# Two unit products of the second node stage, issued in another order on TensorE

## The diff under test

In TensorE's list the first unit product moves from the start of a trip (lag 1) to the end of the trip before (lag 0), ahead of the second `turn_outer`; and the sixth unit product changes places with `turn_a`, so that it stands directly behind the fourth table.

```diff
-            pipeline(pe, NBLK, 4, units(0, 1) + tables(0, 1) + units(2) + [(0, turn)] + units(3, 4) + tables(2) +
-                     [(0, aggregate)] + tables(3) + [(0, turn_a)] + units(5) + [(2, linear)] + units(6) +
-                     [(1, lambda s: turn_outer(s, 0))] + units(7) + [(1, lambda s: turn_outer(s, 1))])
+            pipeline(pe, NBLK, 4, units(1) + tables(0, 1) + units(2) + [(0, turn)] + units(3, 4) + tables(2) +
+                     [(0, aggregate)] + tables(3) + units(5) + [(0, turn_a)] + [(2, linear)] + units(6) +
+                     [(1, lambda s: turn_outer(s, 0))] + units(7) +
+                     [(0, lambda s: unit(s, 0)), (1, lambda s: turn_outer(s, 1))])
```

## The computation

```python
# x0, y0: n x 64 scalars; x1, y1: n x 32 x 3 vectors (x of the node, y the aggregate)
out0 = (einsum('eu,ev,uvw->ew', x0, y0, w000) + INV_SQRT3 * einsum('euk,evk,uvw->ew', x1, y1, w110)) / sqrt(fan0)
out1 = (einsum('eu,evk,uvw->ewk', x0, y1, w011) + einsum('euk,ev,uvw->ewk', x1, y0, w101)) / sqrt(fan1)
```

## Baseline

| | before |
|---|---|
| time, median of three runs | 5202.66 us (5169.92 to 5212.86) |
| the profiled execution's own time | 5194.72 us |
| its span | 5192.9 us |
| granted TensorE clock, mean of the span | 0.902 |
| busy in the span: TensorE, VectorE, ScalarE, GpSimd | 78%, 78%, 61%, 69% |

### Its profile

The page is one execution under the profiler, slowest core; times in us unless marked ns, Lnnn a source line. Parts: engine busy times, 40 slices in busy tenths (PEclk is TensorE's granted clock), DMA queues, the critical chain, the costliest instruction groups (busy, mean ns, idle before and its releaser), DMA issues. The chain is left out here.

```text
span 5192.9 us, 98501 instructions
## 1 busy us (share of the span) xinstructions
PE 4044.3 (78%) x23796; PEld 2711.8 (52%) x23797; DVE 4032.1 (78%) x9126; ACT 3185.5 (61%) x12361; POOL 3575.1 (69%) x3468
## 2 busy tenths in 40 slices
PE   4444444445999999999998777777777689999998
PEld 3333333334888888888886432233322245544444
DVE  5667777665988888888897677777777688889888
ACT  0111111113988888888896666666666577778777
POOL 1777777776666665666663477777777677778777
PEclk9777777776999999999999899999999998889988
DMA  9333333333333333333352233333333700000000
GB/s 347 105 116 117 121 118 114 114 117 91 111 104 106 104 106 101 106 105 105 102 100 41 94 105 109 105 105 110 105 105 110 89 8 5 4 4 5 4 5 5
DMA packets 276613, 470.87 MB, mean 91 GB/s; under 512 B 93671, under 2 KB 173800, under 8 KB 276168
## 3 DMA queue, kind: packets, MB, share of 16 engines
q0 software_dynamic: 116816, 245.30, 17.9%
q1 hardware_dynamic: 143800, 186.07, 12.0%
q10 hardware_dynamic: 15552, 34.71, 1.8%
HBM read 373.55 MB, written 92.28 MB: 90 GB/s over the span
## 5 line engine op out<-in xcount | busy, mean ns | idle before, releaser
L1111 POOL DMA_INDIRECT e_u<-u_table,e_rec x928 | 956.6, 1031 | 551.9 <-DVE e_v L1293 308.5
L1782 PE MATMUL m_p_q<-m_q,m_onehot 128*128 128x512 f32 x1856 | 902.0, 634 | 319.4 <-DVE mix_sum L1827 240.7
L1720 POOL DMA_INDIRECT m_q<-x_table,m_rec x928 | 903.2, 973 | 300.6 <-issue 268.9
L743 POOL DMA_INDIRECT records<-b_stage,b_islot x832 | 842.7, 1013 | 363.8 <-issue 250.4
L1782 PEld LDWEIGHTS m_p_q<-m_q,m_onehot 128*128 128x128 f32 x1856 | 354.2, 200 | 866.5 <-issue 699.7
L2087 ACT ACTIVATE f_prod<-f_p_u,f_agg 128x64 f32<-128x64 f32 x3136 | 687.6, 410 | 174.6 <-PE f_p_u L2000 163.8
L1827 DVE TENSOR_TENSOR mix_sum<-mix_sum,m_p_q 128x512 f32 x928 | 635.7, 685 | 161.3 <-DVE mix_sum L1827 43.9
L766 ACT COPY b_stage<-b_features 128x256 f32<-128x256 f32 x208 | 84.3, 405 | 933.5 <-DMA records<-b_stage,b_islot 894.8
L1736 ACT ACTIVATE m_q<-m_q,m_rec 128x160 f32<-128x160 f32 x928 | 320.9, 416 | 401.7 <-DMA m_q<-x_table,m_rec 401.4
L2000 PE MATMUL f_p_u<-f_w,f_x_t 64*128 64x512 f32 x784 | 476.3, 726 | 30.4 <-ACT f_prod L2087 28.5
L1137 PE MATMUL e_p_v<-w1e,e_ea_t 65*128 x1856 | 460.7, 393 | 29.6 <-issue 26.4
(11 more groups left out here) (337 smaller groups left out, 9538.8 us busy)
## 6 DMA issues: line engine op xcount, KB each, us to landing
b_line_b<-edge_lines SPq DMA_DIRECT2D x52, 1024.0 KB
records<-b_pad_rec ACTq DMA_DIRECT2D x1, 33408.0 KB, 123.5
e_rec<-records SPq DMA_DIRECT2D x58, 576.0 KB, 3.9
m_rec<-records SPq DMA_DIRECT2D x58, 576.0 KB, 3.8
b_features<-in_edge_attr_dram SPq DMA_DIRECT2D x207, 128.0 KB
e_u<-u_table,e_rec POOLq DMA_INDIRECT x928
m_q<-x_table,m_rec POOLq DMA_INDIRECT x928
records<-b_stage,b_islot POOLq DMA_INDIRECT x832, 2.2
```

Source lines behind the costliest of these rows:

```text
L743: nc.gpsimd.indirect_dma_start(dram["rec"], bass.IndirectOffsetOnAxis(ap=islot[0:rows, r, j:j + 1], axis=0), stage[0:rows, r, j, :], None) ...
L1111: nc.gpsimd.indirect_dma_start(u[:, r, j, :], None, dram["u"], bass.IndirectOffsetOnAxis(ap=index[:, q, j, R_COL:R_COL + 1], axis=0)).then ...
L1720: nc.gpsimd.indirect_dma_start(q[:, r, j, 0:QROW], None, dram["x1"], bass.IndirectOffsetOnAxis(ap=index[:, g, j, R_COL:R_COL + 1], axis=0))\
L1782: nc.tensor.matmul(p_q[s.slot(SUMS) * T + j][:, :], onehot[:, s.slot(SUMS), j, :], q[:, r, j, Q_X:QEND], start=True, stop=True).then_inc(s ...
```

## Measured

Change in run time: -1.0%.

| | before | after |
|---|---|---|
| time, median of six runs | 5189.74 us (5169.92 to 5212.86) | 5136.78 us (5128.98 to 5140.34) |
| the profiled execution's own time | 5194.72 us | 5128.98 us |
| its span | 5192.9 us | 5127.2 us |
| granted TensorE clock, mean of the span | 0.902 | 0.910 |

The ratio is 0.9895, with a 95% interval of 0.9867 to 0.9923: 53 us, about 1% faster. The profiled pair is some 13 us further apart than the medians.

What follows compares the result with a forecast made beforehand. The prediction took one loop through ScalarE's copies, TensorE's products and ScalarE's scalings to bound the last stage. A mean saving of 0.95 us over 49 blocks, 47 us in all, gave 5155 us, between 5105 and 5205.

Steps and rivals of the forecast that it cites:

- The loop: Last stage: ScalarE's copies, TensorE's aggregate-to-seventh-unit-product chain and ScalarE's scalings set the block period; overlapping two products returns about 0.95 us.
- The size at full clock: Last stage's blocks at full clock: the fourth table and sixth unit product side by side save 0.85 us each.
- The low clock: Last stage at half clock: overlap returns near twice the full-clock 0.95 us; mean saving taken as 0.95 us, not 0.85.
- The cap: Last stage: VectorE, busy 93.36 of 100 us, sets the period after at most some 1.2 us saved per block.
- The first half: TensorE's list in the last stage: the earlier first unit product fills TensorE's wait for ScalarE's copy; put at nothing.
- The way to slower: Last stage: TensorE granted the low clock more often, losing some 66 us, to 5220 us; chance 0.09.

## Looking back

### Why the prediction came out, and where its terms did not

The forecast was 5155 us, 47 us under the 5202.66 us of the first three runs. The change made the kernel 1.05% faster (5189.74 to 5136.78 us, ratio 0.9895, interval 0.9867 to 0.9923), and the main cause is the one forecast: the fourth table and the sixth unit product use different row halves of TensorE, and as neighbours they run side by side, 1.13 us for both where each took 1.12 us. With the sixth unit product moved to the table's row half (its own weights left out), in the same order, the kernel took 5218.17 us beside 5202.93, ratio 1.0032: the gain is gone. The forecast gave more weight to a change within 1% (0.48) than to faster by over 1% (0.43); the outcome lies just past that line.

- **The loop.** The forecast said that TensorE's work from the aggregate to the seventh unit product, for which ScalarE waited 2.24 us, carries the period of a block. It held: from the start of the fourth table to the start of the linear TensorE took 1.32 us instead of 2.28, the 0.96 us of a forecast 0.95; that wait fell to 1.27 us, and the period with it. With both products on one row half the wait was up to 2.64 us, and a full-clock block took 19.02 us. The Trainium skill, in "TensorE: Matmul & The Clock Gate", Part 3 on packing small matmuls, says that small matmuls placed in different tiles of the array run concurrently; the trace agrees, with starts 0.01 us apart on different rows and 0.96 us apart on the same.
- **The size at full clock.** The forecast took 0.85 us a block, 42 us in all. In the measured kernel full-clock blocks went from 19.01 to 18.42 us, 0.59 us or 28 us for 48 blocks. The term was too large there: the two blocks that follow the one with a trip boundary still take 18.6 to 18.8 us. With 16 blocks a trip instead of 4, where the loop runs only once, the change takes 18.95 to 18.14 us, 0.81 us, and 38 us between the two kernels' times.
- **The low clock.** The forecast added 0.10 us a block for it, 5 us, since a product costs twice as much at half clock (in the trace of the kernel before 2.07 us, and 1.12 at full clock). This was the term most in error: the profile shows 207 us at the low clock in the stage before and 81 us after, and 37 of the profile's 65 us go with it; of the 53 us between the medians that leaves about 25, an estimate, the 53 less the 28 above. In the kernel before, seven stretches inside the loop, of 6.5 to 34.5 us, hold most of that time. Six of them began when TensorE had stood 1.5 to 1.8 us for ScalarE after its stop at a trip boundary; the seventh, of 34.0 us, began inside a block after a wait of 0.85 us, just ahead of a boundary. Other falls inside blocks, but for the stage's end, lasted 3 to 3.5 us. In the changed kernel the stretches at boundaries are shorter, mostly 10.5 us. With 16 blocks a trip the kernel before had only the short ones besides the stage's end, 57.5 us in all, and took 5130.28 us. That the length hangs on the two products side by side rests on one profile of each kernel, and they agree: 81 us, and 121.5 with the sixth unit product's move alone, where they overlap; 207, 271.5 (the same order on one row half) and 288.5 (the first unit product's move alone) where they do not. How the clock decides it is not settled.
- **The two errors offset each other**: a forecast of 47 us, measured 53 us. That the totals lie so near is in part luck.
- **The cap.** The forecast let VectorE set the period after 1.2 us of gain. VectorE is nearly full now (98.81 of 100 us busy in a full-clock window, 17.90 of 18.14 us a block with 16 a trip), but after 0.81 us, though 0.96 us went from TensorE's path. With 16 a trip ScalarE now waits for VectorE's sums in every block, 12.5 us in 47 waits from 4200 to 5060 us, where without the change it was 5.8 us in 11. VectorE's own work rose by 0.12 us a block and 0.24 us stay unfilled, so there was less room than the difference to 100 suggests. That VectorE takes the missing 0.15 us is likely and not shown by a run.
- **The first half**, the first unit product ahead of the outer's second turn, was put at nothing. This step missed: alone it made the kernel slower, 5228.94 us beside 5202.93, ratio 1.0058 (1.0032 to 1.0085), with 288.5 us of low clock in its profile. Its full-clock blocks were as long as before, 19.05 us beside 19.01, so the loss lies in the low clock; why it lasts longer stays open. The second half alone, the sixth unit product ahead of the turn of the aggregate, took 5127.6 us, ratio 0.9875 (0.9825 to 0.9925), beside 0.9895 for both; whether the first half still costs anything next to the second is within these intervals and left open.
- **The way to slower**, more time at the low clock, went the other way for the whole change, but it is what the first half did by itself.

### What to carry to other kernels

Where a list of products on half of the rows sits on the critical loop, order it so that neighbours use different halves and nothing stands between them (here it was a full-height turn that also waits for ScalarE's copy, and no run parts the two reasons); check in the timeline that their starts coincide. Price a TensorE change separately for the stretches at the low clock, where a block can become TensorE-bound, and not by the full-clock saving alone. A stop of one engine at a trip boundary is worth looking for: here a loop unrolled so far that it runs once gave the kernel before 1.2%, as much as the change itself within the intervals.

### What the runs showed of the hardware

The half clock lasted through busy work. In the kernel before, the window of one of its two longest low stretches (length, PE, PEld, DVE, ACT, POOL, clock):

```profile
4387.50:4421.50 34.00, 33.92 (x80) 18.08 (x79) 20.21 (x16) 19.51 (x87) 19.54 (x17) 0.50 0.02 5
```

In the changed kernel, one of its usual ones:

```profile
4533.50:4543.50 10.00, 9.93 (x24) 5.65 (x26) 8.61 (x6) 6.00 (x29) 9.46 (x5) 0.51 0.00 0
```

TensorE was busy by its records in 33.92 of 34.00 us at half clock, 1.2 GHz, without the clock rising. It had fallen after TensorE waited 0.85 us for ScalarE's copy, the first of these rows, and ahead of ScalarE's stop at the trip boundary, the second:

```profile
4385.53 0.66 PE L2024 MATMUL f_p_o<-ident,f_outer 128*128 128x128 f32 x4 [0.85 <-ACT f_o_t L2095]
...
4388.91 3.38 ACT L2087 ACTIVATE f_prod<-f_p_u,f_agg 128x64 f32<-128x64 f32 x16 [0.94 <-issue]
```

ScalarE's stop at the trip boundary at 4531.77 took 1.34 us in the changed kernel. This is the row of such stops in the list of waits there, from 4200 to 5060 us (total, times, longest); with 16 blocks a trip the list has no such row:

```profile
ACT f_prod L2088 <- issue: 9.9, 7, 1.6
```

The Trainium skill, in "Advanced Engine Details and Errata", Control Flow Timing, gives about 108 ns for a compare-and-branch. The stop seen here is more than ten times that.

What fills it is not proved, but the trace has a candidate. From 4530.00 to 4530.25 the changed kernel starts one transfer of 8 KB on a queue that the profile calls "instruction" (packets, MB, share of the engines):

```profile
q14 instruction: 1, 0.01, 8.6%
```

In nine of these stops, six in the changed kernel and three in the kernel before, such a transfer began 1.7 to 1.85 us before ScalarE went on. In the kernels with 16 blocks a trip such transfers run too, and ScalarE has no such stop.
